# Batch layer norm scaling moved to VectorE, masks on TensorE, quarter-wise stack transfers and a new instruction order in a causal attention and gated FFN kernel

**Profiler page.** One profiled execution on the slowest core, in us unless ns is written; L12 is line 12 of the kernel. 1 busy time (PEld: TensorE's weight loads), 2 busy tenths in 40 slices (PEclk: granted clock), 3 DMA queues, 4 the chain that ended last, 5 costly groups with the idle time before them and its releaser, 6 DMA issues.

```text
span 103.8 us, 2915 instructions; the slowest of 8 cores (102.9 to 103.8 us)
## 1 busy us (share of the span) xinstructions
PE 92.7 (89%) x1142; PEld 51.3 (49%) x1142; DVE 66.9 (64%) x132; ACT 64.2 (62%) x128; POOL 51.8 (50%) x103
## 2 busy tenths in 40 slices
PE   4995599999799999799999899899999999999650
PEld 3683284444533889354445644544375623533530
DVE  5680582880499936989989989869499830300480
ACT  0523027848555244988959758999964799894200
POOL 7849900198958910365545543475722574545000
PEclk9999959999999999999999999999999999999999
DMA  1881000033631024316100000000000003000003
GB/s 47 190 240 54 0 0 0 28 114 110 200 113 51 0 62 152 101 59 205 53 8 0 3 6 2 8 0 3 6 0 3 0 6 104 0 0 6 0 0 101
DMA packets 7196, 5.29 MB, mean 51 GB/s; under 512 B 1168, under 2 KB 6928, under 8 KB 7184
## 3 DMA queue, kind: packets, MB, share of 16 engines
q1 hardware_dynamic: 5664, 4.13, 13.5%
q10 hardware_dynamic: 1520, 0.98, 3.5%
HBM read 1.38 MB, written 0.52 MB: 18 GB/s over the span
## 4 chain that ended last, share of the span: by engine, by line
PE 68%; ACT 11%; DVE 7%; issue 5%; POOL 4%; DMA 3%; DVEq 0%
PE ov L742 16%; PE s L722 11%; PE s L646 10%; ACT probs L472 9%; PE s L698 8%; PE s L665 4%; DMA x_nat<-in_x 3%; POOL x_hat L265 3%; PE ov L652 3%; PE s L652 3%; PE s L631 3%; PE s L637 3%; PE s L706 2%; PE s L677 2%; DVE rowmax L521 1%
## 5 line engine op out<-in xcount | busy, mean ns | idle before, releaser
L521 DVE TENSOR_REDUCE rowmax<-s 128x2 f32<-128x1024 f32 (+3 forms) x64 | 44.6, 752 | 8.6 <-PE s L706 8.0
L472 ACT ACTIVATE probs<-s 128x512 f32<-128x512 f32 x80 | 42.2, 604 | 7.3 <-PE s L722 6.7
L371 POOL TENSOR_SCALAR_AFFINE_SELECT probs<-probs 128x256 f32<-128x256 f32 (+1 forms) x56 | 23.6, 439 | 21.7 <-ACT probs L472 21.6
L722 PE MATMUL s<-stack 64*64 64x384 bf16 (+3 forms) x256 | 22.2, 306 | 0.6 <-ACT probs L472 0.3
L742 PE MATMUL ov<-probs,v_cols 128*32 128x512 f32 (+3 forms) x256 | 22.4, 442 | 0.3
L698 PE MATMUL s<-stack 64*64 64x512 bf16 (+7 forms) x256 | 16.7, 292 | 1.2 <-issue 0.7
L722 PEld LDWEIGHTS s<-stack 64*64 64x64 bf16 x256 | 8.3, 105 | 13.9 <-ACT probs L472 10.4
L359 POOL TENSOR_TENSOR hT<-hT,gate_s 128x512 f32<-128x512 f32 x6 | 7.9, 1327 | 8.7 <-ACT hT L410 7.5
L698 PEld LDWEIGHTS s<-stack 64*64 64x64 bf16 x256 | 7.2, 105 | 8.5 <-issue 4.1
L706 PE MATMUL s<-diag,ident_b 64*64 64x128 bf16 (+1 forms) x160 | 10.7, 206 | 0.0
L742 PEld LDWEIGHTS ov<-probs,v_cols 128*32 128x32 f32 x256 | 5.7, 108 | 6.7 <-issue 5.6
(11 more groups left out here) (88 smaller groups left out, 100.7 us busy)
## 6 DMA issues: line engine op xcount, KB each, us to landing
stack<-parts SPq DMA_DIRECT2D x24, 128.0 KB, 2.7
x_nat<-in_x SPq DMA_DIRECT2D x1, 256.0 KB, 5.8
stack<-mT_sb SPq DMA_DIRECT2D x16, 4.0 KB
y<-y_sb SPq DMA_DIRECT2D x1, 256.0 KB, 2.6
wg_int<-in_wg ACTq DMA_DIRECT2D x1, 192.0 KB, 4.2
wu_int<-in_wu ACTq DMA_DIRECT2D x1, 192.0 KB, 5.5
wd_int<-in_wd ACTq DMA_DIRECT2D x1, 192.0 KB, 5.9
x_nat<-in_x ACTq DMA_DIRECT2D x1, 128.0 KB, 2.5
```

Source lines behind the costliest of these rows:

```text
L371: nc.gpsimd.affine_select(out=part, in_=part, compare_op=ALU.is_ge, fill=0.0, base=0, pattern=[[0, part.shape[1]], [1, 128]], channel_mult ...
L472: nc.scalar.activation(probs[n % 2][:, i, :], bank[BANK["key", m]], ACT.Exp, scale=float(E) ** -0.5).then_inc(exp_done, 1)
L521: last = nc.vector.tensor_reduce(rowmax[:, n % 2, :, group], s1[m % 2][:, :, col:col + width], AXIS_X, ALU.max)
L722: last = mm(dst[G * h:G * h + G, col:col + L - 128 * j], stack[b][rows, 2 * slot + 1, 128 * j + G * h:128 * j + G * h + G], stack[b][rows, ...
```

**Timings so far.**

- time, median of 3 runs: 106.07 us (105.53 to 106.11)
- the profiled execution's own time: 105.55 us
- its span (core 4, the slowest): 103.8 us
- spans of all cores: 102.9 to 103.8 us
- busy: PE, PEld, DVE: 92.7, 51.3, 66.9 us
- busy: ACT, POOL: 64.2, 51.8 us
- stack<-parts DMAs: 24 of 128 KB, 2.7 us to landing

**Reference program.**

```python
# x: (16, 512, 128) f32; 16 heads of 8; hidden 384
xn = (x - mean(x)) / sqrt(var(x) + 1e-5)
q, k, v = xn @ Wq, xn @ Wk, xn @ Wv                  # per head
a = softmax(where(tril, q @ k.T / sqrt(8), -inf))
s = (a @ v) @ Wout
h = silu(xn @ wg.T / 127) * (xn @ wu.T / 127)
g = silu(h @ wd.T / 127)
y = x + s * g
```

**Modification.**

- `scale` (x_hat of batch 0) moves from GpSimd to VectorE; three later fills of GpSimd wait until the x_hat that stands before them in the order is made.
- `spread` moves a quarter (32 partitions of `parts`, 64 KB) instead of a half in each DMA, 48 DMAs instead of 24, each with its own semaphore count; the weights' columns are laid out to suit.
- pass 1 takes the two sides (row groups of TensorE) in the order 1, 0 after an odd number of `key` units, else 0, 1.
- `key` words may carry `!m`. Where the word of a pair's second unit (an odd number) has it, TensorE masks both units of the pair: small matmuls of `ident_b` and a new constant `late` add a large negative number before the exponential, and GpSimd leaves the pair alone. In the new text eleven words carry the mark; ten have even numbers, and one is odd (unit 7 of n = 7), so one pair of the 40 is masked so.
- `down` of the second batch is made and read in two pieces of 256 tokens; the addition of x for the first batch moves from GpSimd to VectorE.
- The order is new: `q0` and `k0` stand earlier and `v0`, `v1` later, the first `row` stands ahead of `v1`, one read of `ov` stands before the last `at`.

```diff
 ORDER_TEXT = """
-zero0 norm0 gu xT0.0@o xT0.1@b1 gate0.0@a0 v0@a1 hat0!p norm1 gate0.1@o vset0 hat1 q0@b1 hi0.0 res0.0 k0@a0
-hi0.1 mid0.0 up0.0 res0.1 xT1.0@o xT1.1@a1 mid0.1 gate0.2 hi1.0 q1@b1 vset1 k1@o up0.1 lo0.0 wd up0.2 up1.0
-hi1.1 lo0.1 gate1.0 res1.0 zero1 v1 res1.1 row row up1.1 gate1.1 row mid1.0 row mid1.1 gate1.2 lo1.0!p row up1.2
...
-key key key at key key on@b1 key key at key key at key key at key key at at at at on@b1 on@a0 ev ev oT!v oT!v@b0
-out@b1 out
+norm0 gu hat0 vset0 xT0.0@o xT0.1@a0 up0.0@b1 hi0.0 norm1 q0@b0 hi0.1 hat1 mid0.0!p gate0.0@a0 res0.0 vset1
+k0@b1 res0.1 late gate0.1 up0.1@o mid0.1 xT1.0@a0 gate0.2 xT1.1@o up0.2@b0 hi1.0 lo0.0 up1.0 q1@a1 gate1.0@b1
+k1@o lo0.1 res1.0 v0 wd row mid1.0!p row zero0 hi1.1 up1.1 row zero1 v1 gate1.1 lo1.0!p row row gate1.2 res1.1
...
+key!m at at mx key key!m key key!m at key key ev!v key at key!m key key!m at key key!m at key!m key key!m key
+key at at at on at ev at ev on@b1 on@a1 oT oT@b0 out@b1 out
 """
...
+def masked_by_pe(n, r):
+    return READER.get(("key", UNITS * n + 2 * r + 1)) == "m"
...
-        def scale(engine, b):
+        def scale(b):
...
-                engine.tensor_scalar(x_hat[b][:, t, :], x_nat[b][:, t, :], moments[b][:, t, 0:1], rstd[b][:, t:t + 1],
+                nc.vector.tensor_scalar(x_hat[b][:, t, :], x_nat[b][:, t, :], moments[b][:, t, 0:1], rstd[b][:, t:t + 1],
...
-            src = bass.AP(parts[b], 64 * half * parts_pitch + i * L, [[parts_pitch, 64], [(3 + j - i) * L, 2], [1, L]])
-            dst = bass.AP(stack[b], pair * pitch + SL * half * L, [[8 * pitch, 16], [L, SL], [1, L]])
+            src = bass.AP(parts[b], 32 * g * parts_pitch + i * L, [[parts_pitch, 32], [(3 + j - i) * L, 2], [1, L]])
+            dst = bass.AP(stack[b], pair * pitch + 4 * g * L, [[8 * pitch, 16], [L, 4], [1, L]])
...
-            spread_half(0, 0)
-            spread_half(0, 1)
+            for g in range(QUARTERS):
+                spread_quarter(0, g)
...
+            def out_of_the_way(name):
+
+                if HATS_BEFORE[name]:
+                    pool.wait_ge(xhat[HATS_BEFORE[name] - 1], T)
...
-                    mask(n, i // 2)
+                    if not masked_by_pe(n, i // 2):
+                        mask(n, i // 2)
...
-                if g % 2 == 0 and t == 0:
-                    pe.wait_ge(stack_in[b][g // 2], 16 * len(PAIRS))
+                if t == 0:
+                    pe.wait_ge(stack_in[b][g], 16 * len(PAIRS))
...
+                sides = (1, 0) if KEYS_BEFORE["row", m] % 2 else (0, 1)
...
+                if masked_by_pe(n, r):
+                    pe.wait_ge(late_ready, 3)
+                    for d, j, col in PASS2[r]:
+                        for h in range(2):
+                            last = mm(dst[G * h:G * h + G, col:col + G * h + G], ident_b[rows, rows], late[rows, G - G * h:2 * G],
+                                      start=False, stop=True, skip_group_check=True)
```

More of the change, by code:

```diff
@@ L1 @@
+import itertools
 from contextlib import ExitStack
@@ L48 @@
 UNITS = 2 * len(PASS2)
-MASKS = 7
-MASKS_FOR = (2, 6, 7, 6)
+HELD_BY = {0: (0, 1), 1: (2, 3), 3: (2, 3), 2: (4,)}
 ATTENDS = [(0, 0, L), (1, 128, L), (3, 384, L), (2, 256, L)]
 N_A = len(ATTENDS)
-NORMS = [(half, 0, T) for half in range(2 * NB - 1)] + [(2 * NB - 1, 0, T // 2), (2 * NB - 1, T // 2, T)]
-OUTS = [(b, 0, T) for b in range(NB - 1)] + [(NB - 1, 0, T // 2), (NB - 1, T // 2, T)]
+LAST_PIECES = [(0, 2), (2, 4)]
+NORMS = [(half, 0, T) for half in range(2 * NB - 1)] + [(2 * NB - 1, t0, t1) for t0, t1 in LAST_PIECES]
@@ L65 @@
+OUTS = [(b, 0, T) for b in range(NB - 1)] + [(NB - 1, t0, t1) for t0, t1 in LAST_PIECES]
 ORDER_TEXT = """
-zero0 norm0 gu xT0.0@o xT0.1@b1 gate0.0@a0 v0@a1 hat0!p norm1 gate0.1@o vset0 hat1 q0@b1 hi0.0 res0.0 k0@a0
-hi0.1 mid0.0 up0.0 res0.1 xT1.0@o xT1.1@a1 mid0.1 gate0.2 hi1.0 q1@b1 vset1 k1@o up0.1 lo0.0 wd up0.2 up1.0
-hi1.1 lo0.1 gate1.0 res1.0 zero1 v1 res1.1 row row up1.1 gate1.1 row mid1.0 row mid1.1 gate1.2 lo1.0!p row up1.2
-row row mx down0!s row tab lo1.1!p row down1@o row key key row key row mx key key key key row key at key row key
@@ L75 @@
-out@b1 out
+norm0 gu hat0 vset0 xT0.0@o xT0.1@a0 up0.0@b1 hi0.0 norm1 q0@b0 hi0.1 hat1 mid0.0!p gate0.0@a0 res0.0 vset1
+k0@b1 res0.1 late gate0.1 up0.1@o mid0.1 xT1.0@a0 gate0.2 xT1.1@o up0.2@b0 hi1.0 lo0.0 up1.0 q1@a1 gate1.0@b1
+k1@o lo0.1 res1.0 v0 wd row mid1.0!p row zero0 hi1.1 up1.1 row zero1 v1 gate1.1 lo1.0!p row row gate1.2 res1.1
+up1.2 row row lo1.1!p down0 mx row tab down1 row mid1.1 row down2@o key row key key row key mx key key row key
+key row key key at row key key row key row at at mx key key row key at key key row row key key at key row key
@@ new lines @@
+key at mx row key key key at row key at ev row key key on row key key row at key key key row at mx at key row
+key key row key at at row key key key row at row key key at at mx key ev!v key wo row key row key!m key on key
+key row at row row key!m key oT at mx row key!m key row key at at key row key key at key key key out@a0 key
+key!m at at mx key key!m key key!m at key key ev!v key at key!m key key!m at key key!m at key key!m at key!m key
+key at at at on ev at ev on@b1 on@a1 oT oT@b0 out@b1 out
@@ L114, with masks_until @@
 ATTENDS_BEFORE, OV_READ_BEFORE = before("at"), before("ev")
+HATS_BEFORE, KEYS_BEFORE = before("hat"), before("key")
+def masked_by_pe(n, r):
+    return READER.get(("key", UNITS * n + 2 * r + 1)) == "m"
+def masks_until(n, r):
+    return sum(len(set(j for _, j, _ in PASS2[k])) for q in range(n + 1) for k in range(len(PASS2) if q < n else r + 1)
+               if not masked_by_pe(q, k))
 LAST_ROW = max(k for k, (name, _) in enumerate(ORDER) if name[0] == "row")
@@ L154, in build @@
         diag_f, diag = sb("diag_f", [128, G]), sb("diag", [128, 2, G], BF16)
+        late_f, late = sb("late_f", [128, 2 * G]), sb("late", [128, 2 * G], BF16)
         spare = sb("spare", [128, 2])
@@ L191, in build @@
         ident_set, ident_ready, identb_ready, diag_ready = (sem(n) for n in ("ident_set", "ident_ready", "identb_ready", "diag_ready"))
+        late_ready = sem("late_ready")
         q_set, k_set = [sem(f"q_set{b}") for b in range(NB)], [sem(f"k_set{b}") for b in range(NB)]
@@ L199, in build @@
         mid_out, lo_done = ([[sem(f"{n}{b}_{u}") for u in range(2)] for b in range(NB)] for n in ("mid_out", "lo_done"))
-        stack_in = [[sem(f"stack_in{b}_{half}") for half in range(2)] for b in range(NB)]
+        stack_in = [[sem(f"stack_in{b}_{g}") for g in range(QUARTERS)] for b in range(NB)]
         s1_full, s1_red = sem("s1_full"), sem("s1_red")
@@ L204, in build @@
         silu_done, up_out, h_done, tf_done = (sem(n) for n in ("silu_done", "up_out", "h_done", "tf_done"))
-        g_done = [sem(f"g{b}_done") for b in range(NB)]
+        g_done = [sem(f"g{q}_done") for q in range(len(OUTS))]
         rden_done, on_ready, sg_done, stored = (sem(n) for n in ("rden_done", "on_ready", "sg_done", "stored"))
@@ L261, in split_lo, with piece, add_x @@
                                  ALU.subtract).then_inc(lo_done[b][u], 1)
-        def scale(engine, b):
+        def scale(b):
             for t in range(T):
-                engine.tensor_scalar(x_hat[b][:, t, :], x_nat[b][:, t, :], moments[b][:, t, 0:1], rstd[b][:, t:t + 1],
-                                     ALU.subtract, ALU.mult).then_inc(xhat[b], 1)
+                nc.vector.tensor_scalar(x_hat[b][:, t, :], x_nat[b][:, t, :], moments[b][:, t, 0:1], rstd[b][:, t:t + 1],
+                                        ALU.subtract, ALU.mult).then_inc(xhat[b], 1)
+        def piece(q):
+            b, t0, t1 = OUTS[q]
+            return b, slice(128 * t0, 128 * t1)
+        def add_x(engine, waits, q):
+            b, t0, t1 = OUTS[q]
+            cols = slice(128 * t0, 128 * t1)
+            waits.wait_ge(sg_done, q + 1)
+            engine.tensor_tensor(y_sb[b][:, cols], y_sb[b][:, cols], x_nat[b][:, t0:t1, :].rearrange("p t d -> p (t d)"),
+                                 ALU.add).then_inc(y_done[q], 1)
         def tokens(t, b):
@@ L271, in build, with spread @@
         pitch, parts_pitch = 2 * SL * L, 6 * L
-        def spread(eng, b, half, pair):
+        def spread(eng, b, g, pair):
             i, j = PAIRS[pair]
-            src = bass.AP(parts[b], 64 * half * parts_pitch + i * L, [[parts_pitch, 64], [(3 + j - i) * L, 2], [1, L]])
-            dst = bass.AP(stack[b], pair * pitch + SL * half * L, [[8 * pitch, 16], [L, SL], [1, L]])
-            eng.dma_start(dst, src).then_inc(stack_in[b][half], 16)
+            src = bass.AP(parts[b], 32 * g * parts_pitch + i * L, [[parts_pitch, 32], [(3 + j - i) * L, 2], [1, L]])
+            dst = bass.AP(stack[b], pair * pitch + 4 * g * L, [[8 * pitch, 16], [L, 4], [1, L]])
+            eng.dma_start(dst, src).then_inc(stack_in[b][g], 16)
         def blocks_of(b, u):
@@ L295, in _, with spread_quarter @@
             sp.dma_start(x_nat[1][:, :, :], tokens(x, 1)).then_inc(x1_in, 16)
```

(110 more changed lines are left out.)

1 line of the change is left out of this document (removed).

**Estimate beforehand.** TensorE was taken to bound the kernel. 2.1 + 1.2 + 0.5 + 0.6 - 0.5 = 3.9 us won gave 102.2 us; with 0.7 us given back, 102.9 us was predicted, between 101.2 and 104.9.

**Effect.** The edit saved 6.1% of the run time.

| | before | after |
|---|---|---|
| time, median | 106.09 us (105.53 to 107.0) | 99.29 us (99.09 to 100.29) |
| ratio, with 95% interval | | 0.9387 (0.9329 to 0.9446) |
| span of the profiled execution | 103.8 us | 97.4 us (core 6), 96.5 us (core 4) |
| first gate or up matmul, median of cores | 12.18 us | 9.67 us |
| last matmul, median of cores | 99.89 us | 93.21 us |

The kernel is 6.8 us faster; 3.2 us had been forecast. Stretches are shown for core 4, the slowest core before, and where cores differ, the median or all of them are given.

What follows compares the result with a forecast made beforehand.

Steps and rivals of the forecast that it cites:

- the 0.7 us to be given back: Main loop: VectorE, busy 14.00 of 15 us, may make rows and units that arrive earlier wait for maxima; 0.7 us off.
- The earlier start: Serial chain before the first projection: four x_hat blocks take about 1.1 us on VectorE, not GpSimd's 3.14; 2.1 us won.
- all on the path: Start: the whole 2.1 us from x_hat was to count, since the scaled weights are there by then.
- The clock: First projections: a shorter gap behind the warm-up lets TensorE's clock, 0.83 between 10 and 20 us, fall less; 1.2 us won.
- The wait for the stack: Before the first rows: TensorE's 0.70 us idle should go with quarters and earlier q, k; 0.5 us won.
- The 0.3 us for alternating sides: Pass 1: alternating the two sides may give 0.3 us.
- The 0.3 us for the earlier read of ov: Before the last attention matmul: reading ov earlier may give 0.3 us.
- The masks: TensorE masks only one pair, eight matmuls, at a cost of 0.5 us.
- The other side: Loop: TensorE waits for maxima and exponentials, 0.1 us in each of 40 tiles, clock falls as before; about 106.7 us; slower 0.08.

**Why the kernel got faster, and why the forecast was too small.**

The main cause is the start, and two changes in it: x_hat of batch 0 on VectorE, and GpSimd's big fills held back until it is made. With these two alone in the old kernel the time was 102.17 us, ratio 0.9596 (0.9515 to 0.9677): 4.3 of the 6.8 us. With the move of x_hat alone it was 104.89 us, ratio 0.9925 (0.9843 to 1.0007), which is not clear of noise. The two together make the first projection earlier and keep TensorE's clock from falling. The second cause is the new order of the work, worth 1.6 us behind the projections and about 0.4 within them.

In the median core, against what was forecast (us):

| stretch | before | after | won | forecast |
|---|---|---|---|---|
| up to the first projection | 12.18 | 9.67 | 2.5 | 2.1 |
| projections | 21.04 | 18.54 | 2.5 | 1.7: clock 1.2, stack 0.5 |
| from the last projection to the last matmul | 66.63 | 64.99 | 1.6 | -0.6: sides 0.3, read of ov 0.3, masks -0.5, given back -0.7 |
| behind the last matmul | 3.53 | 3.38 | 0.15 | 0 |

**The step that failed: the 0.7 us to be given back, in a loop that was to get 0.6 us slower in all.** The forecast expected TensorE to wait for row maxima once the work arrived earlier, since VectorE was busy 14.00 of 15 us. It also gave the new order of the loop nothing but the earlier read of ov. The third line of the table is 2.2 of the 3.6 us that the forecast fell short. Two runs keep the start and the order apart. With the two changes of the start in the old kernel, the stretch began at 28.59 us instead of 33.54 on core 4 and took 66.64 us, against 66.62 before: an earlier stream of work costs nothing. With x_hat back on GpSimd in the new kernel, it began later (29.94 against 28.12 us) and took 65.05 us, against 65.00: the order wins its 1.6 us whatever the start. VectorE stayed as busy (13.92 of 15 us), yet TensorE's idle time in the stretch fell from 3.02 (66.62 - 63.60) to 1.64 us (65.00 - 63.36), and its busy time by 0.24 us although the mask matmuls were added. A high busy share of an engine that works ahead of the bottleneck was read as a limit; the waits would have said otherwise. The longer ones of TensorE behind the projections, before:

```profile
PE s L665 <- ACT o_ev L410: 0.9, 2, 0.6
PE s L609 <- DVE o_norm L552: 0.3, 1, 0.3
PE s L722 <- ACT probs L472: 0.3, 1, 0.3
PE s L698 <- DVE rowmax L521: 0.2, 1, 0.2
```

and after:

```profile
PE s L785 <- ACT probs L522: 0.5, 2, 0.3
PE s L657 <- DVE o_norm L603: 0.2, 1, 0.2
PE s L714 <- ACT o_ev L458: 0.2, 1, 0.2
```

Row maxima were 0.2 us of them before and are not among them after; the wait for the read of ov (o_ev) went from 0.9 to 0.2.

**The earlier start: right mechanism, with one gain and one limit left out.** The forecast took GpSimd's 3.14 us for four blocks against about 1.1 on VectorE and put 2.1 us on it (its own figures give 2.0). The first projection moved by 2.5 us. With x_hat put back on GpSimd in the new kernel it stood at 11.44 us, so the move of x_hat won 1.8 us (11.44 to 9.67). The other 0.7 us (12.18 to 11.44) came with x_hat still on GpSimd, because no fill ran beside `var_e`, an operation on four elements per partition: it took 0.17 us, and 0.94 before on core 4. When x_hat was moved without holding the fills, `var_e` took 2.74 us, and nearly all of the gain was lost. The forecast had neither. The Trainium skill, page "SBUF — State Buffer", section "Who interferes with whom", says that VectorE and GpSimd share a pair of SBUF ports as an exclusive lock and that the loser blocks for the whole instruction, with `tensor_scalar` among the operations that can take the pair. The traces agree: in three places the small operation ended 0.02 to 0.03 us after the end of the fill (6.29 against 6.27, 8.04 against 8.01, 11.40 against 11.38).

What the forecast called "all on the path" is not so any more. x_hat is complete at 8.20 us in the median core, 2.9 us earlier than before (11.11), but the transposes of x_hat stand behind the warm-up matmuls on TensorE, and those end at 8.0 to 9.4 us. On five of the eight cores the first projection stands 1.04 to 1.05 us behind the end of the warm-up; two of them (9.36 and 9.40 us) are the slowest cores of the execution. On core 4, where x_hat is last, the projection follows x_hat by 0.99 us; by that core 6 (x_hat complete at 8.46, first projection at 10.45) could start about 1.0 us earlier. That is an estimate. No run shortened the warm-up of the new kernel, and a shorter one may cost the clock.

**The clock: right mechanism, mis-sized.** The forecast gave it 1.2 us. A warm-up of 60 instead of 46 matmuls in the old kernel, which holds the clock and starts the projections no sooner, cut them, less the wait for the stack, from 20.6 to 20.7 us on all cores to 18.9 to 19.0: 1.7 us. The granted clock between 10 and 20 us went from 0.83 to 1.00. The forecast had read little more than the first pair of projections (1.68 against 0.86 us; that pair takes 1.10 even at 1.00). v0 and the second gate ran partly at the lower level too: 1.92 and 1.33 us for what took 1.05 and 1.02 at 1.00.

**The wait for the stack: right.** The forecast gave 0.5 us to it after the 0.70 us of core 4. Over the eight cores it was 0 to 0.70 us before, 0.38 in the median, and it is gone on all of them. An earlier q and k do not do this alone: with the longer warm-up, which makes both earlier, and the stack still sent in halves, two of six cores waited 0.02 us or less and the others 0.32 to 0.70. With the old order and the stack in quarters seven cores did not wait and one waited 0.09 us. So the quarters are the likely cause, from one execution of that kernel; a late start can still bring the wait back, as with x_hat on GpSimd in the new kernel, where one core waited 1.17 us. The new order of the projections gave another 0.4 us (18.93 to 19.09 with the old order, 18.54 with the new), which the forecast did not have.

**The 0.3 us for alternating sides: wrong.** With the sides fixed the new kernel needed the same 65.00 us for the stretch behind the projections.

**The 0.3 us for the earlier read of ov: partly right.** The wait for it fell by 0.7 us, more than forecast. But from the last `key` matmul to the last addition core 4 needed 7.93 us before (93.44 to 101.37) and 8.19 after (85.99 to 94.18), since other work stands behind that matmul now. TensorE's idle time from there to its last matmul fell from 1.11 to 0.37 us; the drain as a whole did not get shorter.

**The masks: right in size.** Only one pair of units was masked by TensorE, and its eight matmuls took 0.6 us of busy time, 0.5 forecast. No run took them out, so what they cost in time is not shown.

```profile
L793 PE MATMUL s<-late,ident_b 64*64 64x64 bf16 (+1 forms) x8 | 0.6, 203 | 0.0
```

**The other side did not happen.** It wanted a wait of 0.1 us in each of 40 tiles; behind the projections no wait of a matmul for a row maximum is left in the list above.

Open: which part of the new order wins the 1.6 us. The stack in quarters, the `down` in pieces and the addition of x on VectorE were not taken back one by one. With the old order in the new kernel the stretch took 68.32 us, 1.45 of them a wait that a third `down` brought in, so that these changes do not seem to win it by themselves (about 66.9 us is left), but that run has no repeat.

**What to carry to other kernels.**

When work moves off an engine, look at what stands behind it in that engine's queue: it will move up, and may stop another engine's short operation for its whole length. A small operation that takes many times its usual duration, and ends together with a long one of the neighbour, is the sign to look for in the timeline. Keep TensorE fed across the gap between the warm-up and the first real matmul; but once the chain beside it is shorter, see whether the warm-up itself has become what the first real matmul waits for. And read what the bottleneck waits for rather than how busy its feeders are.

**What the runs showed of the hardware.**

A VectorE `tensor_scalar` of 128x4 elements in SBUF, 0.17 us by itself, lasted 0.94, 1.26 and 2.74 us while GpSimd filled 128x2048 elements (1.81 us each, two in a row in the longest case). In the kernel before it started at 5.25 to 5.71 us on the eight cores and ended at 6.29 to 6.30 on all of them. The four `bn_aggr` of the same engine beside the first of these fills took 0.38 us, as without one. The fill itself was not lengthened.

TensorE's granted clock after the warm-up differs from core to core in one execution. With x_hat alone on VectorE it was 1.00 between 10 and 20 us on two cores, 0.83 on five and 0.66 on one. The two at 1.00 had had 0.86 and 1.11 us of matmuls between 8 and 10 us, the one at 0.66 none; their spans were 101.0, 101.3 and 104.2 us. That figure alone does not decide it: in the kernel before all cores had had 1.17 to 1.56 us of matmuls there and all were at 0.83. At 1.00 the engine runs at 2.4 GHz; the lower figures are averages of stretches at 1.2 and at 2.4 GHz.

The clock can fall late as well. In the old kernel with the two changes of the start it was at 0.50 from 96 us on on four of the eight cores, and their stretch up to the last matmul took 67.2 to 67.5 us instead of 66.6.
